# GpSimd's wait for the landing of its gathers, kept at every second group of the attention loop

### What is the reference?

```
h = (x @ W).reshape(n, HEADS, OUT_C)
e = leaky_relu(a1[src] + a2[dst])
ex = exp(e - segment_max(e, dst)[dst])
alpha = ex / segment_sum(ex, dst)[dst]
out = segment_sum(h[src] * alpha, dst)
```

### Which lines change?

The wait at L852 is kept only at groups 2, 4, 6, ..., 202. `relations` never has it, before or after.

```
         for g in range(z.NGT):
             if g >= R:
                 p.wait_ge(room, g - R + 1)
-            if landed and g >= 1:
+            if landed and g >= 2 and g % 2 == 0:
                 p.wait_ge(gathered[(g - 1) % R], 16 * G * ((g - 1) // R + 1))
             p.sem_inc(go, 1)
```

### What does the profiler show before the change?

The page is one execution under the profiler, slowest core; times in us unless marked ns, Lnnn a source line. Parts: engine busy times, 40 slices in busy tenths (PEclk is TensorE's granted clock), DMA queues, the critical chain, the costliest instruction groups (busy, mean ns, idle before and its releaser), DMA issues. The chain is left out here.

```text
span 7273.9 us, 102556 instructions
## 1 busy us (share of the span) xinstructions
PE 5182.2 (71%) x25352; PEld 3643.3 (50%) x25607; DVE 4196.6 (58%) x9436; ACT 1495.1 (21%) x2795; POOL 3732.2 (51%) x3885
## 2 busy tenths in 40 slices
PE   6856666666666666449958999777777777665495
PEld 4435545454545454336635444465555555554363
DVE  4337777777777777733446000377777776766433
ACT  1212222222222222224422333100000000000131
POOL 3446666666666666231233000477777777775324
PEclk8978888888888888759979999888888888887598
DMA  4523333333333333322321444333333333333244
GB/s 147 171 76 90 90 90 90 91 90 91 90 90 90 91 90 91 83 102 92 100 84 68 164 160 165 129 109 108 108 108 109 108 108 109 106 105 99 82 127 141
DMA packets 360152, 770.67 MB, mean 106 GB/s; under 512 B 91010, under 2 KB 225056, under 8 KB 346720
## 3 DMA queue, kind: packets, MB, share of 16 engines
q0 software_dynamic: 174720, 490.64, 23.9%
q1 hardware_dynamic: 178256, 272.40, 10.9%
q10 hardware_dynamic: 7056, 6.43, 0.3%
HBM read 575.54 MB, written 208.31 MB: 108 GB/s over the span
## 5 line engine op out<-in xcount | busy, mean ns | idle before, releaser
L855 POOL DMA_INDIRECT rg_ring<-y_dram,src_at x1624 | 1550.7, 955 | 1195.5 <-POOLq L933 700.9
L855 POOL DMA_INDIRECT ga_ring<-h_dram,src_at x1624 | 1560.8, 961 | 995.2 <-issue 920.6
L1640 PE MATMUL rg_psS<-rg_ring,rg_hot_w 128*128 x4032 | 1162.3, 452 | 412.7 <-SPq L832 315.2
L1066 PE MATMUL ga_psS<-ga_msg,ga_hot 128*128 128x280 f32 x4032 | 1332.6, 496 | 18.3 <-DVE ga_msg L1203 12.9
L1640 PEld LDWEIGHTS rg_psS<-rg_ring,rg_hot_w 128*128 128x128 f32 x4032 | 912.7, 231 | 658.5 <-issue 492.9
L1066 PEld LDWEIGHTS ga_psS<-ga_msg,ga_hot 128*128 128x128 f32 x4032 | 966.3, 247 | 312.6 <-DVE ga_msg L1203 32.1
L1753 DVE TENSOR_SCALAR rg_hot_t<-rg_psB,pair_node,place 128x1024 bf16<-128x1024 f32 x255 | 341.2, 1338 | 615.7 <-PE rg_psB L942 615.7
L1449 PE MATMUL rr_psY<-rr_wr,rr_xt 128*128 128x512 f32 x1568 | 676.1, 594 | 2.5 <-DMA rr_xt<-x_dram 2.5
L1203 DVE SCALAR_TENSOR_TENSOR ga_msg<-ga_psW,ga_ring 128x2112 f32<-128x2112 f32 x253 | 591.7, 2339 | 0.0
L1104 PE MATMUL ga_psI<-ident,ga_sta 128*64 128x128 f32 x257 | 90.4, 352 | 688.7 <-ACT ga_sta L1041 688.6
L1449 PEld LDWEIGHTS rr_psY<-rr_wr,rr_xt 128*128 128x128 f32 x1568 | 298.7, 191 | 377.9 <-issue 374.6
(11 more groups left out here) (336 smaller groups left out, 7357.1 us busy)
## 6 DMA issues: line engine op xcount, KB each, us to landing
y_dram<-rr_big SPq DMA_DIRECT2D x98, 1024.0 KB, 3.8
f_x<-xg_dram SPq DMA_DIRECT2D x224, 128.0 KB, 2.1
yg_dram<-f_y SPq DMA_DIRECT2D x224, 128.0 KB, 1.7
ga_ring<-h_dram,src_at POOLq DMA_INDIRECT x1624
rg_ring<-y_dram,src_at POOLq DMA_INDIRECT x1624
xg_dram<-x SPq DMA_DIRECT2D x2, 6272.0 KB, 35.1
f_w<-L_ffn_W SPq DMA_DIRECT2D x16, 512.0 KB
h_dram<-op_row SPq DMA_DIRECT2D x49, 136.0 KB
```

The costliest lines, as they stand in the source:

```text
L855: p.indirect_dma_start(ring[:, (g % R) * G + j, :], None, table, bass.IndirectOffsetOnAxis(ap=rows[:, g * G + j:g * G + j + 1], axis=0)).t ...
L1066: o = pe.matmul(psS[:, u % 2, 0:MROW], hot[:, u, j, :], msg[:, u % 2, j, :], start=j == 0, stop=j == G - 1)
L1640: o = pe.matmul(psS[:, u % 2, 0:C], hot_w[:, u % 2, j, :], rows[:, j, :], start=j == 0, stop=j == G - 1)
```

### What were the times without the change?

| | |
|---|---|
| device time, median of 3 runs | 7264.18 us |
| span of the profiled execution | 7273.9 us |
| TensorE / VectorE / ScalarE / GpSimd busy | 71% / 58% / 21% / 51% |
| gathers of the attention loop (L855, `ga_ring`) | 1624, 961 ns each in the mean |
| gathers of the relations loop (L855, `rg_ring`) | 1624, 955 ns each in the mean |
| HBM traffic over the span | 108 GB/s |

### What did the forecast say?

The prediction took GpSimd's landing wait to bound the attention loop. Its terms, −244 + 0 + 0 + 1 = −243 us, taken from the 7264.2 us median gave 7021 us, range 6992 to 7075 us.

### Faster or slower?

Run time went down by 3.4%.

The changed kernel takes 7022.62 us (median of 4 runs, 7017.33 to 7022.92), the kernel before 7265.03 us on the same chip: the ratio is 0.9664, with a 95% interval of 0.965 to 0.9678. That is 242 us less; the forecast was 7021 us, in a range of 6992 to 7075. The profiled execution spans 7021.0 us, 252.9 less than that of before. About 10 us of that are not the change: a span lies some 2 us under the time of its execution (7021.0 for 7022.85), so the profiled execution of before took some 7276 us, where the median is 7265.

The account below looks back on a forecast made before the run.

Parts of the forecast that it names:

- What bounds the loop: Attention loop: it goes at GpSimd's pace, held by a landing wait with a gap of some 2.6 us after each eighth gather.
- (a): Price of the 101 landing waits removed from the attention loop: 244 us saved, between 231 and 267 us.
- the single gap: Price of one wait from GpSimd's timeline: 2.59 − 0.30 = 2.29 us, 231 us for 101 waits.
- the two loops: Price from the gather spans of attention and relations loops: 2.47 us for each wait, 250 us for 101.
- (b): Waits kept at even groups: they get no longer after 16 gathers in a row; cost 0, bounds 0 and 30 us.
- The rival of longer landings: Landing waits at even groups lengthen with more gathers in flight: slower, 7284 us with 2.6 us more; chance 3%.
- (c): Wait for room, fed by SyncE and VectorE's steps: GpSimd stays the bound; cost 0, bound +10 us.
- The margin that I gave: VectorE's steps must average 9.14 us; with a floor of 7.87 and highest 8.49, about a tenth is to spare.
- the rival of a full ring: The removed wait comes back as a full ring or in another queue: nothing gained, 7264 us; chance 3%.
- (d): Attention loop's end, from GpSimd's last gather to VectorE's last step: 47 us stay, 1 us added for larger lag.
- The signs: Changed trace: 2.6 us gaps at every second group only, gathers within about 2300 us, line 1152 idle some 320, gathers 957 ns.
- the rule on the shared port pair: GpSimd can't write descriptors while VectorE holds their ports; gathers held up in the denser attention loop would give 7611 us; chance 1%.

Follow-up runs that it names:

- e3: Changed kernel with the landing wait also at every second group of the relations loop, 101 waits more: 7264.3 us.
- e6: Changed kernel with the landing wait also at every group of the relations loop, 202 waits more: 7514.0 us.
- e2: Changed kernel with the attention loop's landing wait only at every fourth group, 50 waits in place of 101: 6897.9 us.
- e1: Changed kernel with no landing wait at all in the attention loop: 6783.4 us.
- e7: Changed kernel with 5 ring slots in place of 7 in the attention loop, relations keeping 7: 7431.0 us.
- e8: Kernel before, all 202 waits, with the increment of go moved ahead of the landing wait: 7141.9 us against 7269.5.
- e4: Changed kernel with the attention loop's landing wait at every group, 202 waits, but ahead of the group's fifth gather: 6781.9 us.
- e5: Changed kernel with the attention loop's landing wait at every group, 202 waits, but ahead of the group's second gather: 6916.1 us.

### Why was the prediction right?

**What bounds the loop.** Right. GpSimd stands still behind its own wait, and the loop takes what its gathers take. With 202, 101, 50 and 0 waits they span 2543.7, 2296.6, 2171.4 and 2056.3 us: 2.45, 2.46 and 2.30 us for each wait taken away. The last of these holds the first sign of room; without the 5.2 us gap it is 2.4. The first may hold some of what the profiled execution of before took too long: by the medians of the runs it is 242 / 101 = 2.40.

**(a) The price.** 244 us was forecast; the gathers' span fell by 247.1 in the profiles, the time by 242 in the runs. The two ends were 231 us from the single gap and 250 from the two loops. A price between them, near the second, was right, and so was what the prediction took to lie between: half of the 1 us stalls (10 of 21) went with half of the waits. The gaps ahead of a group's first gather fell from 529.3 us in sum to 294.7, so by 234.6 (their mean is 2.62 us, a little over the 2.59 of the single gap). The gaps inside a group fell by 10.0, which is the stalls, and the gathers themselves took 2.4 us less. That just half went follows from where they stand: every ninth group, so every second of them is even. e3 and e6 show that the relations loop was a fair measure of a loop without waits, since it pays the same 2.4 us when it has them.

**(b) The waits that stay.** Their gap is 2.61 us, as before, and a landing is used after 3.02 us in the median, as before. Cost 0, as forecast. The rival of longer landings falls with that, and with e2.

**(c) Steps and room.** The steps had to average 9.14 us and average 9.13. The margin that I gave, about a tenth, is there: e1 runs them at 8.19, a tenth less, and the gathers still set the pace. One reading was off: the landing that `room` carries is not 2.5 groups old but two, 3 × 11.3 − 7 × 1.26 − 3.0 = 22 us, which is old enough. Seven slots are enough; with five, room becomes the wait that was taken away (e7). So the rival of a full ring was a real mechanism, two slots away; with six there is one such wait, at the start.

**(d) Tail.** From the last gather to VectorE's last step are 2766.4 − 2719.5 = 46.9 us, as before (47).

**The signs.** Idle time at line 1152 was to fall to some 320 us and fell to 338.1; the rest of what the steps gained went out of their busy part, 7.80 us without idle time in place of 7.87. SyncE's waits for messages were to stay few; they are 10. VectorE is busy 398.95 / 500 = 0.80 of the time in the changed loop, and the gathers take 951 / 957 / 1171 ns: none is held up. The prediction read the rule on the shared port pair too widely, as if all of VectorE's busy time could count. The Trainium skill ("SBUF — State Buffer", SBUF: two separate sides) has GpSimd locked out of writing descriptors while VectorE runs an instruction in a 2-port mode; two SBUF inputs count only against a GpSimd instruction that reads SBUF. The 2.34 us instruction of each step (L1203) has one input in PSUM and one in SBUF (`ga_psW` and `ga_ring` in the earlier trace rows), and nothing here shows it in such a mode. So the page gives no reason to expect that it holds gathers up, and this loop, in which none is stretched, is no test of the rule.

What the prediction didn't see is that a quarter of the waits' price is not the landing at all (128 us of 202 × 2.45 in e8, stalls included), so that the change was not the cheapest way to get at it, and half of what there was to get: e4 keeps a landing wait in every group and is 241 us faster than the changed kernel, as is e1 with none.

### What carries over to other kernels?

Where a loop goes at the pace of an engine that issues work and then waits for its landing, the time at stake is what passes between its last issue and its next, less the time of one issue, times the number of such waits; a loop of the same kernel without the wait gives the number for whole loops, stalls and all. If the wait is needed, put it where what it waits for has already happened (here four issues further on) and leave nothing between it and the next issue. Ask what would hold the engine next, and count how many slots that is away. And list small stalls by their place in the loop, not only by their number: here that shows a period of nine groups which their number hides.

### What did the hardware show beyond that?

- A semaphore increment between a standing wait and the next gather costs GpSimd 0.5 us each time (gap of 2.62 against 2.10 us, e8).
- A stall of 1 us stands ahead of the second gather of every ninth group, from group 14 to 194, if GpSimd has just stood still in that group: 21 with 202 waits in either loop, and in e5 too, where no increment follows the wait; 11, 5 and 0 with 101, 50 and 0 waits, which are those of the 21 groups that wait; none in e8. With six slots it is every tenth group, with five every eleventh. No run shows the cause.
- 1624 gathers of 128 rows made one after the other every 1.26 us land no later than 8 with a pause behind them. From the last start of a group to ScalarE's use of it, the median is 3.01 us in e1 (no wait) and 3.02 in the kernel before.
- Handing the same landing on through SyncE's queue, with its value load and its look at the messages, costs GpSimd 0.8 us more than waiting for it itself (3.41 against 2.6 us, e7).
